# A routed mixture of experts on one core: block registers read ahead, bias operands of 128 rows, slot tables in 16 bits

**Trace summary.** How to read it: one execution, slowest core, us unless ns; L and a number is a source line. 1 busy time by engine, 2 the same in 40 slices (tenths; PEclk the granted TensorE clock), 3 DMA queues, 4 the chain that set the end, 5 groups by cost and what they waited for, 6 DMA issues and landing times. The chain is left out here.

```text
span 1758.3 us, 30956 instructions
## 1 busy us (share of the span) xinstructions
PE 1581.4 (90%) x10819; PEld 1350.8 (77%) x10819; DVE 884.0 (50%) x1556; ACT 676.5 (38%) x1396; POOL 753.2 (43%) x563
## 2 busy tenths in 40 slices
PE   4999999996999999977699999999996799989987
PEld 4899999986889999975567676666765578877766
DVE  5444444435888864357344444444443522266735
ACT  3455555555666643322022332333322311133354
POOL 3444444436776721022445656565564300022223
PEclk9999999998999999975789999999999699999988
DMA  5234334454455410025114244433222500022001
GB/s 204 67 133 132 133 132 133 133 186 156 144 181 181 144 38 1 1 89 201 34 28 112 40 114 111 111 76 77 43 40 31 161 0 1 0 56 54 2 1 48
DMA packets 96689, 155.07 MB, mean 88 GB/s; under 512 B 18449, under 2 KB 68226, under 8 KB 95518
## 3 DMA queue, kind: packets, MB, share of 16 engines
q1 hardware_dynamic: 82910, 134.48, 22.3%
q0 software_dynamic: 13632, 18.62, 6.6%
HBM read 111.98 MB, written 41.09 MB: 87 GB/s over the span
## 5 line engine op out<-in xcount | busy, mean ns | idle before, releaser
L1503 DVE TENSOR_SCALAR x_ga<-bank 128x512 f32<-128x512 f32 x71 | 49.1, 692 | 270.8 <-PE bank L726 270.8
L1442 POOL TENSOR_TENSOR x_af<-x_gu,x_sg 128x512 f32<-128x512 f32 x71 | 90.6, 1276 | 170.4 <-DVE x_gu L1516 157.7
L1447 POOL DMA_INDIRECT m_sums<-x_y,m_ids x71 | 113.2, 1595 | 40.0 <-issue 17.7
L724 PE MATMUL bank<-ring,x_hi 128*128 x284 | 129.2, 455 | 0.0
L913 DVE TENSOR_TENSOR hl<-hf,hh 128x256 fp32r<-128x256 f32 x152 | 126.0, 829 | 0.2 <-ACT hh L882 0.2
L1470 ACT ACTIVATE x_hi<-bank 128x256 fp32r<-128x256 f32 x71 | 27.2, 384 | 253.2 <-PE bank L1399 253.2
L379 POOL TENSOR_TENSOR e_lo<-e_raw,e_hi 128x512 fp32r<-128x512 f32 x48 | 60.5, 1288 | 145.2 <-ACT e_hi L599 145.2
L947 DVE TENSOR_TENSOR hf<-bank,ge 128x256 f32<-128x256 f32 x152 | 64.0, 421 | 105.9 <-ACT ge L889 104.2
L889 ACT ACTIVATE ge<-bank 128x256 f32<-128x256 f32 x152 | 58.2, 383 | 151.8 <-PE bank L726 151.6
L726 PE MATMUL bank<-ring,x_lo 128*128 x284 | 114.1, 402 | 0.0
L725 PE MATMUL bank<-ring,x_hi 128*128 x284 | 113.7, 400 | 0.0
(11 more groups left out here) (381 smaller groups left out, 4838.9 us busy)
## 6 DMA issues: line engine op xcount, KB each, us to landing
ring<-m_split SPq DMA_DIRECT2D x8, 3072.0 KB
m_split<-e_hi SPq DMA_DIRECT2D x48, 256.0 KB, 3.4
m_split<-e_lo SPq DMA_DIRECT2D x48, 256.0 KB, 3.7
w0s<-in_c_Wi SPq DMA_DIRECT2D x11, 1024.0 KB, 7.1
w1s<-in_c_Wi SPq DMA_DIRECT2D x11, 1024.0 KB, 7.2
w2s<-in_c_Wo SPq DMA_DIRECT2D x11, 1024.0 KB, 5.7
wsub<-in_c_wT SPq DMA_DIRECT2D x32, 256.0 KB, 3.3
e_raw<-in_m_guT SPq DMA_DIRECT2D x32, 256.0 KB, 4.2
```

Source lines behind the costliest of these rows:

```text
L724: pe.matmul(out, w[0], x[0], start=start, stop=False)
L1442: pool.tensor_tensor(af[b % 2][:, :], gu[b % 2][:, :], sg[b % 2][:, :], ALU.mult).then_inc(x_a, 1)
L1447: pool.indirect_dma_start(scr[3], bass.IndirectOffsetOnAxis(ap=ids[:, b:b + 1], axis=0), y[b % 2][:, :], None, bounds_check=N + P - 1, com ...
L1503: dve.tensor_scalar(ga[b % 2][:, :], banks[2 * (b % 2)][:, :], LIMIT, None, ALU.min)
```

**Timings so far.**

| what | us |
|---|---|
| median of three runs | 1758.57 |
| the profiled execution, its time | 1760.11 |
| its span | 1758.3 |
| TensorE matmul busy, whole span | 1581.4 (90%) |
| VectorE, ScalarE, GpSimd busy, whole span | 884.0, 676.5, 753.2 |
| routing stage, 805.20 to 859.80: length | 54.60 |
| the same: TensorE, VectorE, GpSimd busy; granted clock | 39.25, 40.42, 27.23; 0.65 |
| expert stage, 867.50 to 1352.60: length | 485.10 |
| the same: TensorE, VectorE, ScalarE, GpSimd busy; granted clock | 446.21, 209.33, 147.06, 273.09; 0.98 |
| starts of the first bias product of blocks 0 and 1 (granted clock 0.50) | 867.47, 877.45 |
| starts of the last three scatters to `m_sums` | 1353.86, 1358.47, 1363.07 |

**Computes.**

```python
logits = x @ router_weight.T + router_bias            # x: 2048 x 256
topk_logits, topk_idx = jax.lax.top_k(logits, 4)
topk_w = jax.nn.softmax(topk_logits, axis=-1)
combine = zeros((2048, 8)).at[arange(2048)[:, None], topk_idx].set(topk_w)
gate_up = einsum('nd,ejd->nej', x, gate_up_proj) + gate_up_proj_bias
gate, up = split(gate_up, 2, axis=-1)
gate = minimum(gate, 7.0)
up = clip(up, -7.0, 7.0)
act = (up + 1.0) * gate * sigmoid(1.702 * gate)
out = einsum('nei,edi->ned', act, down_proj) + down_proj_bias
y = einsum('ned,ne->nd', out, combine)
```

**Modification.** Six things are changed. (1) TensorE reads the two registers of block i+1 between the gate half and the up half of block i. (2) The bias operands get 128 rows, of which rows 2 to 127 hold zeros, and `x_one` is a 128-row operand with ones in its first two rows. (3) The down bias is added in the expert stage by one more matmul per block, and its products, copies and stores leave `route`; `m_sums` is filled with zeros in the first stage instead. (4) The combine weights are written beside the rows in `m_rows` (264 numbers a row) and fetched with them; VectorE picks the block's weight. (5) The slot tables hold a row number and a tile number, both exact in bf16, and are made by bf16 matmuls; ScalarE makes one of the two operands and GpSimd the other. (6) There are four row buffers for three, and a scatter is issued one step earlier.

```diff
         scr = [nc.dram_tensor("m_split", (EM, P, 2, MW), F32).ap(), nc.dram_tensor("m_split_bias", (2, EM, 2 * IM), F32).ap(),
-               nc.dram_tensor("m_rows", (N + P, D), F32).ap(), nc.dram_tensor("m_sums", (N + P, D), F32).ap()]
+               nc.dram_tensor("m_rows", (N + P, D + EM), F32).ap(), nc.dram_tensor("m_sums", (N + P, D), F32).ap(),
+               nc.dram_tensor("m_split_down_bias", (2, EM, D), F32).ap()]
...
-                tables = [sb("m_ids", [P, NBK], I32, c), sb("m_weights", [P, NBK], F32, c), sb("m_after", [1, NBK], I32, c),
-                          sb("m_slot", [1, NBK], I32, c), sb("m_end", [1, EM], I32, c)]
+                tables = [sb("m_ids", [P, NBK], I32, c), sb("m_after", [1, NBK], I32, c),
+                          sb("m_slot", [1, NBK], I32, c), sb("m_end", [1, EM], I32, c), sb("m_hot", [P, NBK, EM], F32, c)]
...
-                ringb = sb("ringb", [2, RING, 2 * IM], F32R, c)
+                ringb = sb("ringb", [P, RING, BW], F32R, c)
...
-                sp.dma_start(scr[2][N:N + P, :], xT[:, 0, N:N + D]).then_inc(e_zero, 16)
-                sp.dma_start(scr[3][N:N + P, :], xT[:, 0, N:N + D]).then_inc(e_zero, 16)
+                sp.dma_start(scr[2][N:N + P, 0:D], xT[:, 0, N:N + D]).then_inc(e_zero, 16)
+                sp.dma_start(scr[2][N:N + P, D:], xT[:, 1, N:N + EM]).then_inc(e_zero, 16)
+                sp.dma_start(scr[3].rearrange("(t p) d -> p t d", p=P), bcast(xT[:, 0, N:N + D], 1, PAIRS + 1)).then_inc(e_zero, 16)
...
-    sp.dma_start(ringb[:, k, :].bitcast(F32), scr[1][:, e, :]).then_inc(m_ring[k], 16)
...
+    sp.dma_start(ringb[0:2, k, 0:2 * IM].bitcast(F32), scr[1][:, e, :]).then_inc(m_ring[k], 16)
+    sp.dma_start(ringb[0:2, k, 2 * IM:].bitcast(F32), scr[4][:, e, :]).then_inc(m_ring[k], 16)
...
+                for k, t in enumerate((dbh, dbl)):
+                    sp.dma_start(scr[4][k, :, :], t[:, :].bitcast(F32)).then_inc(g_bias_out, 16)
...
+                act.activation(ringb[:, :, :], xT[:, 0, N:N + 1].unsqueeze(2).to_broadcast([P, RING, BW]), ACT.Copy).then_inc(g_bias_zero, 1)
...
+        num_of = sb("m_num_of", [1, NBK])
         ps = sb("m_ps", [1, NBK])
-        L = [sb(f"m_lowhot{k}", [P, PAIRS, P]) for k in range(2)]
+        L = [sb(f"m_lowhot{k}", [P, PAIRS, P], BF16) for k in range(2)]
         H = [sb(f"m_blockhot{k}", [P, PAIRS, NBK]) for k in range(2)]
-        R = [sb(f"m_blockval{k}", [P, PAIRS, 2, NBK]) for k in range(2)]
-        cbT = sb("cbT", [EM, N])
...
-                sp.dma_start(db[:, :], io["m_db"]).then_inc(r_in, 16)
-                for h in range(2):
-                    sp.wait_ge(r_b, NTB * (h + 1))
-                    sp.dma_start(scr[3][h * N // 2:(h + 1) * N // 2, :].rearrange("(t p) d -> p t d", p=P),
-                                 acc[:, h * PAIRS // 2:(h + 1) * PAIRS // 2, :]).then_inc(m_z, 16)
+                sp.wait_ge(r_cb, 1)
+                sp.dma_start(scr[2][0:N, D:].rearrange("(t p) e -> p t e", p=P), cb[:, :, :]).then_inc(m_cb, 16)
+                sp.wait_ge(m_cb, 16)
...
-                pe.wait_ge(r_cb, 1)
-                for t in range(PAIRS):
-                    mm = pe.transpose(banks[4 + t // 4][0:EM, (t % 4) * P:(t % 4 + 1) * P], cb[:, t, :], ident[:, :])
...
-                            mm = pe.matmul(banks[4 + 2 * (tb % 2) + b][:, tt * D:(tt + 1) * D], cbT[:, t * P:(t + 1) * P],
-                                           db[:, :], start=True, stop=True)
...
-                pool.wait_ge(r_slots, 1)
                 for k in range(TOP_K):
                     pool.wait_ge(r_hot, k + 1)
                     wait(pool, r_tab, k - 1)
-                    pool.tensor_tensor(R[k % 2][:, :, 0, :], H[k % 2][:, :, :], bcast(idv[:, k, :], 2, NBK),
-                                       ALU.mult).then_inc(r_id, 1)
-                    pool.wait_ge(r_w4, 1)
-                    pool.tensor_tensor(R[k % 2][:, :, 1, :], H[k % 2][:, :, :], bcast(w4[:, k, :], 2, NBK),
-                                       ALU.mult).then_inc(r_w, 1)
+                    pool.tensor_tensor(R[k % 2][:, :, 1, :], H[k % 2][:, :, :], bcast(late[:, :], 2, NBK),
+                                       ALU.mult).then_inc(r_tile, 1)
...
-                for q in range(PAIRS // 4):
-                    act.wait_ge(r_ct_ready, q + 1)
-                    act.activation(cbT[:, q * TB:(q + 1) * TB], banks[4 + q][0:EM, :], ACT.Copy).then_inc(r_ct, 1)
-                for tb in range(NTB):
-                    act.wait_ge(r_b_ready, tb + 1)
-                    for b in range(2):
-                        t = 4 * tb + 2 * b
-                        act.activation(acc[:, t:t + 2, :], banks[4 + 2 * (tb % 2) + b][:, :].rearrange("p (t d) -> p t d", d=D),
-                                       ACT.Copy).then_inc(r_b, 1)
+                for k in range(TOP_K):
+                    act.wait_ge(r_hot, k + 1)
+                    wait(act, r_tab, k - 1)
+                    act.activation(R[k % 2][:, :, 0, :], H[k % 2][:, :, :], ACT.Copy, scale=cols[:, 0:1]).then_inc(r_row, 1)
 
...
+                        dve.wait_ge(r_soft, 2)
+                        then(dve.tensor_tensor(cb[:, :, :], cb[:, :, :], sel[:, :, :], ALU.mult))
+                        then(dve.tensor_reduce(m1[:, :], cb[:, :, :], AX.X, ALU.add))
+                        then(dve.reciprocal(m2[:, :], m1[:, :]))
+                        dve.tensor_tensor(cb[:, :, :], cb[:, :, :], bcast(m2[:, :], 2, EM), ALU.mult).then_inc(r_cb, 1)
...
+                then(dve.tensor_tensor(past[:, :, :], bcast(cum[:, :], 1, NBK), bcast(blk, 2, EM), ALU.is_le))
+                dve.tensor_tensor(hot[:, :, 1:EM], past[:, :, 0:EM - 1], past[:, :, 1:EM], ALU.subtract)
+                dve.tensor_scalar(hot[:, :, 0:1], past[:, :, 0:1], -1.0, 1.0, ALU.mult, ALU.add)
...
-                dve.tensor_scalar(ids[:, :], banks[2][:, 0:NBK], pad[:, :], None, ALU.add)
-                dve.tensor_copy(wts[:, :], banks[2][:, NBK:2 * NBK]).then_inc(r_done, 1)
...
+                dve.tensor_scalar(empty[:, :], banks[2][:, NBK:2 * NBK], 0.0, cols[:, 0:1], ALU.is_equal, ALU.mult)
+                then(dve.tensor_scalar(idf[:, :], banks[2][:, NBK:2 * NBK], float(P), float(N), ALU.mult, ALU.add))
+                then(dve.tensor_tensor(idf[:, :], idf[:, :], banks[2][:, 0:NBK], ALU.add))
+                dve.tensor_tensor(ids[:, :], idf[:, :], empty[:, :], ALU.add).then_inc(r_done, 1)
...
-        one = sb("x_one", [2, P], F32R)
-        onef = sb("x_onef", [2, P])
-        xg = [sb(f"x_rows{k}", [P, D]) for k in range(3)]
+        one = sb("x_one", [P, P], F32R)
+        xg = [sb(f"x_rows{k}", [P, D + EM]) for k in range(4)]
+        wp = [sb(f"x_picked{k}", [P, EM]) for k in range(2)]
+        wt = [sb(f"x_weight{k}", [P, 1]) for k in range(2)]
...
+                def expert_of(b):
+                    return (pe.value_load(after[0:1, b:b + 1], min_val=1, max_val=EM),
+                            pe.value_load(slot_of[0:1, b:b + 1], min_val=0, max_val=RING - 1))
 
                 def gate_up(b):
+                    ready, at = block_of[b]
                     pe.wait_ge(x_xl, b + 1)
                     wait(pe, x_gu, b - 1)
-                    ready = pe.value_load(after[0:1, b:b + 1], min_val=1, max_val=EM)
-                    at = pe.value_load(slot_of[0:1, b:b + 1], min_val=0, max_val=RING - 1)
                     pe.wait_ge(x_ready, ready)
                     for r in range(2):
+                        if r == 1 and on(b + 1):
+                            block_of[b + 1] = expert_of(b + 1)
                         bank = banks[2 * (b % 2) + r]
                         pe.matmul(bank[:, :], one[:, :],
                                   ringb[:, bass.ds(at, 1), r * IM:(r + 1) * IM].rearrange("p s n -> p (s n)"), start=True, stop=False)
...
+                def down(b):
+                    at = block_of.pop(b)[1]
                     pe.wait_ge(x_al, b + 1)
                     wait(pe, x_y, b - 1)
+                    pe.matmul(banks[6 + b % 2][:, 0:D], one[:, :],
+                              ringb[:, bass.ds(at, 1), 2 * IM:].rearrange("p s n -> p (s n)"), start=True, stop=False)
                     for j in range(JT):
                         w = [ring[:, bass.ds(at, 1), part, 2 * KT * IM + j * D:2 * KT * IM + (j + 1) * D].rearrange("p s n -> p (s n)")
                              for part in range(2)]
-                        mm = mm3(pe, banks[6 + b % 2][:, 0:D], [a[b % 2][:, j, :] for a in (ah, al)], w, j == 0, j == JT - 1)
+                        mm = mm3(pe, banks[6 + b % 2][:, 0:D], [a[b % 2][:, j, :] for a in (ah, al)], w, False, j == JT - 1)
...
-                    wait(pool, x_tx_ready, b - 2)
-                    pool.indirect_dma_start(xg[b % 3][:, :], None, scr[2], bass.IndirectOffsetOnAxis(ap=ids[:, b:b + 1], axis=0),
-                                            bounds_check=N + P - 1).then_inc(x_rows[b % 3], 16)
+                    wait(pool, x_wt, b - 3)
```

(130 more changed lines are left out.)

57 lines of the change are left out of this document (24 added, 33 removed).

**Outcome.** New time over old: 0.9446, so faster.

The changed kernel takes 1661.18 us (median; 1659.59 to 1661.82, four runs) where the kernel before took 1758.87 us beside it: a ratio of 0.9446, 95% interval 0.9433 to 0.9459, 97.7 us less. The forecast was 1680 us.

The account below looks back on a forecast made before the run. TensorE was taken to bound the expert stage, where the change acts. From 1758.6 us, 62 for the blocks, 14 for routing and 4 for small terms came off and 1 was added: 1680 us, between 1657 and 1712 us.

Parts of the forecast that it names:

- The reads: Expert loop, head of a block: two register reads moved between the halves, behind six products; 0.5 us of the hole goes.
- The two-row products: Expert loop, bias products: with 128-row operands 0.25 us comes back, twice a block.
- The block: Expert loop: a block falls from 6.70 to 5.82 us, down bias product of 0.12 us included; 62 us over 71 blocks.
- The routing stage: Slot tables before the expert stage: one GpSimd product to ScalarE, fewer matmul passes, no down-bias products; 14 us off 54.6 us.
- VectorE lead at 3.6 us a choice: Routing stage: after the change VectorE, with about 3.6 us a choice, sets the pace.
- shorter 16-bit products: Routing stage, table matmuls: sixteen-bit ones need fewer passes; part of the 14 us, no size of its own.
- The small terms: Around the expert stage: registers loaded before the first block and scatters one step earlier, some 4 us together; bias loads cost 1 us.
- three more bias loads: Added transfers: these don't lie under other work and cost one microsecond.
- The weighing on VectorE: Expert loop: it has room, as the scatters do, so no time was charged for it.
- The counter case: Expert stage: TensorE at half clock for 25 more blocks, about 10 us each, giving 1780 us; slower had chance 0.02.

**Why the prediction was right.**

The forecast of 1680 us, 79 us faster, had the direction, the place and the two main causes right, and sized one of them too small; the kernel became 97.7 us faster. **The main cause is TensorE's sequence in the expert loop: register reads that nothing covered, and bias products of two rows. With both put back into the changed kernel it takes 1741.3 us instead of 1661.2, and 80.1 of the 97.7 us are gone.** That number includes what follows from the two, the earlier rise of the clock and the delayed row transfers told below.

**The reads.** The forecast took 0.5 us a block off, because six products of 0.24 us would cover two register reads. They cover them whole: the hole between the last down product and the bias product went from 0.75 to 0.12 us in the median. With the reads alone put back the hole is 0.61 us, the block 6.01 instead of 5.42 us, and the kernel takes 1696.4 us, 35.2 more.

**The two-row products.** The forecast took 0.25 us off for each, from the distance between the bias product and the second one behind it. This term was the one most undersized. With two-row gate and up bias products alone the block is 6.23 us instead of 5.42, 0.40 us for each product, and the kernel takes 1707.2 us, 46.0 more. The forecast counted only the time behind the product; 0.10 us more is lost ahead of it, since the weight load into the two-row operand also waits. In the traces a weight load between 512-column products of 128 rows starts one product (0.23 us) ahead of its matmul, and between 2 and 128 rows it starts with it, in both directions. The Trainium skill, "TensorE: Matmul & The Clock Gate", Part 2, "Step-by-step: what each phase is for", says that weight loads are pulled ahead of running matmuls when row groups don't conflict or when they go to the background buffer; the loads between 128-row products agree with it. A line of its Part 3, "The mechanism", has them overlap with a running matmul only when the row group differs; here loads that share all 128 rows with the running product start 0.23 us ahead and those that change the row count don't, so by this trace that line doesn't hold for this sequence.

**The block.** A block was forecast to fall from 6.70 to 5.82 us; it fell from 6.63 to 5.41 in the median (6.70 was a single, slightly long block). The stage was forecast 62 us shorter and is 77.3. Two steps of it the forecast didn't have, and they oppose each other. TensorE's clock rose from 0.50 to 1.00 at about 857 us, 4 us into the expert products, where before it stayed at 0.50 for 24 us in which TensorE stood still for 1.5 to 2.7 us at the head of each block; that is worth some 7 us. And the row transfers now collide with the weight loads: without the five reloads the kernel takes 1645.0 us, 16.2 less. The gathers then land in 4.5 us at most, with them in up to 9.4. Before the change the landings were as late (8.1 us), but blocks of 6.63 us hid them, and with both edits put back the blocks are even again. So about 15 us of the gain were lost to transfers that had been free. That the time came as near to the forecast as it did is in part luck: without this collision, which the forecast didn't have, the kernel would have been 35 us below the forecast.

**The routing stage.** 14 us were forecast and 14.9 came, and the nearness is luck, since two of the steps didn't hold. The forecast had VectorE lead at 3.6 us a choice and counted on shorter 16-bit products. A choice (one of a token's four experts) takes 5.35 us: VectorE's one-hot operation of 1.34 us takes 3.2 us while GpSimd's product of 4.07 us runs, and that product in turn lasts only 1.9 us beyond the end of VectorE's operation of 2.28 us. The two take turns, so GpSimd's remaining product adds to VectorE's 3.6 us instead of hiding behind them. The Trainium skill, "SBUF — State Buffer", section "SBUF: two separate sides", says that a VectorE operation with two SBUF inputs and a GpSimd operation that reads SBUF exclude each other on a shared port pair; the trace agrees with it. With fp32 tables the kernel takes 1661.9 us, so the 16-bit products are worth nothing measurable here: the clock rose to 1.00 during the fp32 ones, at 830 us, and other work of VectorE hides the rest. With both products of a choice on GpSimd a choice takes 7.2 us, the stage is 6.7 us longer and the kernel takes 1668.4 us, so ScalarE's share is worth about 7 us. The other 8 us of the stage weren't run alone; the trace before shows the likeliest source, the down-bias products, 14 us on TensorE up to 835.2 us, while the first choice's operands were ready at 827.6.

**The small terms.** Four us were forecast for the first block's reads and the scatters issued a step earlier. The way from the tables to the first bias product became 1.3 us shorter, and with the reads put back it is 1.6 us longer again. The end of the stage became 6.1 us shorter, and stays so with the reads and the two-row products put back; that the earlier scatter does it is likely, but wasn't run alone. One us was forecast for three more bias loads; from the last operation on the logits to the first of the routing stage it is 3.0 us instead of 2.0. The rest of the 1.6 us by which the stage starts later is within what its start differs between kernels that are alike up to there (805.2 to 808.0 us). The weighing on VectorE had room, as forecast: no wait of TensorE names it.

**The counter case** was the half clock held for 25 more blocks, for 1780 us. The opposite happened, and the denser the sequence, the shorter the time at 0.50 at the head of the stage: 4 us of expert products with the full change, 17 with the two-row products put back, 30 with the reads put back too. Later the clock fell once among the full blocks, for 3.4 us from the end of a wait of 2.53 us for a gather.

**What to carry to other kernels.**

Where TensorE sets the pace, look at the distance between starts in its own sequence, not at its busy share (92% before): register reads belong behind a row of long products, and a thin product (a bias of two rows) among full ones costs more than a full one with zeros in it. Price a gap on both sides of the odd instruction. Then ask what the old, slower pace had been hiding: here bulk loads that delay small gathers became visible only when the block fell from 6.63 to 5.41 us. And where two engines take turns, add their times; a product moved to a third engine took 1.9 us off each choice.

**What the runs showed of the hardware.**

- A 512-column bias product with 2 rows costs 0.40 us more than the same with 128 rows when its neighbours have 128 rows, though the two move the same columns.
- VectorE's product of 128 x 8 numbers takes 0.98 us when it meets GpSimd's 1.28 us product, and ends 0.03 us after it. The shortest of the same products took 0.16 us, as does the 128 x 8 reduction behind it:

```profile
1053.41 1.28 POOL L1427 TENSOR_TENSOR x_af<-x_gu,x_sg 128x512 f32<-128x512 f32 x1 [0.97 <-DVE x_gu L1506]
...
1053.74 0.98 DVE L1499 TENSOR_TENSOR x_picked<-x_rows,m_hot 128x8 f32<-128x8 f32 x1 [0.41 <-ACT x_y L1466]
...
1054.75 0.16 DVE L1501 TENSOR_REDUCE x_weight<-x_picked 128x1 f32<-128x8 f32 x1
```

- The time at half clock at the head of the expert stage differed between kernels by what TensorE did there. The clock rose to 1.00 at 857 us with the full change and at 869 us with the two-row products put back. With the reads put back it rose at 860 us, fell again for 3.4 us and was back at 867 us; with both it rose at 883 us.
- At the end of one wait of 2.53 us in the otherwise full sequence the clock fell to 0.50 for 3.4 us, in which a row transpose pair took 0.69 us for 0.38.
- A 3 MB load of weights delayed the 128-row gather issued up to 2 us behind it to 8.0 to 9.4 us, where the median is 2.9 us.
